# A graph network on one core: layer norm and split moved beside the second sparse product, the carry loop's merge and last variance moved, ELU with one Exp

### What does this kernel compute?

```python
x = layernorm(x + gcn(x))     # two products with A, a 512 wide MLP between them
x = layernorm(x + gine(x))    # A x plus the sum of relu(edge_attr @ We + be), MLP, batch norms
x = layernorm(x + sage(x))    # two products with A
h = x
for l in range(3):            # PNA layers
    msg = concat(h[src], h[dst]) @ Mw.T + Mb
    mx, mn, mean, var = segment max, min, mean and variance of msg over dst
    agg = concat(mx, mn, sqrt(var), var)
    u = concat(h, agg, agg * logd / 4, agg * 4 / logd) @ Uw.T + Ub
    h = elu(layernorm(leaky_relu(batchnorm(u) @ mix.T + mix_b) + h) * g + b)
x = layernorm(x + h)
```

### Which lines change?

The second product writes the first layer norm and the three parts of its result into slots 3 to 5 of `hs` while it runs, three blocks at a time, and the third product reads slots 3 to 5. DVE's side of c = 1 is written out instead of a loop (`unroll`); ACT's loop has its first turn peeled. `carry_edges` (the scan) runs behind the last block. The turns of the selection matrix and their copies move ahead of the second product, beside its split, in groups of five. In the layers the first merge goes behind pair 9 of the carry loop, the last block's variance is turned after pair 6 and taken in the U loop at b = 5. In the ELU, x = max(y, Exp(min(y, 0)) - 1), with a small Exp ahead of the wait for `s_rstd`.

```diff
-        def beside_edges(eng, c, body, group):
+        def beside_edges(eng, c, body, group, normal=None, unroll=False):
+            def turn(i, edges, past):
                 for s in range(3):
+                    if past:
+                        normal(i - 1, s)
                     if body is not None:
                         body(3 * i + s, s, i)
-                    group(3 * i + (first + s), s, i + before, EC)
+                    if edges:
+                        group(3 * i + (first + s), s, i + before, EC)
+                if normal is not None:
+                    normal(i, 3)
...
+            def normal_rows(i, part, n=3):
+                now = slice(3 * i, 3 * i + n)
+                if part == 3:
+                    dve.wait_ge(s_fin, 4 * (3 * i + n) + finished[0])
+                    for k in range(n):
+                        last = V.bn_aggr(row(mv, 3 * i + k), row(stats, 3 * i + k))
+                    last.then_inc(s_ln_stats, 1)
+                elif part == 0:
+                    dve.wait_ge(s_ln_std, i + 1)
+                    V.reciprocal(rstd[:, now], std[:, now]).then_inc(s_ln_rstd, 1)
+                    dve.wait_ge(s_ln_rstd, i + 1)
+                    for k in range(n):
+                        last = V.tensor_scalar(row(x, 3 * i + k), row(agg, 3 * i + k), row(mv, 3 * i + k)[:, 0:1],
+                                               rstd[:, ds(3 * i + k, 1)], ALU.subtract, ALU.mult)
+                    last.then_inc(s_ln_x, 1)
+                elif part == 1:
+                    dve.wait_ge(s_ln_hi, i + 1)
+                    V.tensor_tensor(agg[:, now, :], x[:, now, :], hs[:, now, 3, :], ALU.subtract).then_inc(s_ln_rest, 1)
+                else:
+                    dve.wait_ge(s_ln_mid, i + 1)
+                    V.tensor_tensor(hs[:, now, 5, :], agg[:, now, :], hs[:, now, 4, :], ALU.subtract).then_inc(s_ln_lo, 1)
...
+                elif c == 1:
+                    beside_edges(dve, c, take, edge_chain, normal_rows, True)
+                    carry_edges()
+                    normal_rows(NB // 3, 3, 1)
+                    for s in range(3):
+                        normal_rows(NB // 3, s, 1)
+                    dve.wait_ge(s_ln_lo, NB // 3 + 1)
...
-            layer_norm(None, 2)
-            by_groups(normalized(x, agg))
-
-            split(2, x, 0)
+            dve.sem_inc(s_rows, 2)
...
-                for i in range(PAIRS):
...
-                take_part(NB - 1)
-                dve.wait_ge(s_own, PAIRS * l + PAIRS)
-                dve.wait_ge(s_vu, NB * l + (NB + 1))
...
+                    if i == PAIRS - 4:
+                        for part in range(4):
+                            merge(0, part)
                 for b in range(NB):
+                    if b == GB:
+                        take_part(NB - 1)
+                        dve.wait_ge(s_vu, NB * l + (NB + 1))
...
-                        upper = told_by(V.tensor_scalar(agg[:, past, :], agg[:, past, :], 0.0, -1.0, ALU.max, ALU.add))
+                        V.scalar_tensor_tensor(x[:, past, :], g[:, past, :], -1.0, agg[:, past, :], ALU.add,
+                                               ALU.max).then_inc(s_grp, 1)
                     if i < NG:
                         dve.wait_ge(s_dve, scaled)
-                        V.tensor_tensor(agg[:, now, :], agg[:, now, :], on_group(4), ALU.add).then_inc(s_y, 1)
-                    if 1 <= i <= NG:
-                        dve.wait_ge(s_dve, upper)
-                        V.tensor_tensor(x[:, past, :], agg[:, past, :], g[:, past, :], ALU.add).then_inc(s_grp, 1)
+                        shifted = told_by(V.tensor_tensor(agg[:, now, :], agg[:, now, :], on_group(4), ALU.add))
                     if i >= 2 and l + 1 < LAYERS:
                         take_g(l + 1, i - 2)
+                    if i < NG:
+                        dve.wait_ge(s_dve, shifted)
+                        V.tensor_scalar(g[:, now, :], agg[:, now, :], 0.0, None, ALU.min).then_inc(s_y, 1)
...
+            def normal_rows(i, part, n=3):
+                now = ds(3 * i, n)
+                if part == 0:
+                    act.wait_ge(s_ln_stats, i + 1)
+                    A.activation(std[:, now], mv[:, now, 1:2].rearrange("p b s -> p (b s)"), ACT.Sqrt,
+                                 bias=eps[:, 0:1]).then_inc(s_ln_std, 1)
+                    act.wait_ge(s_ln_x, i + 1)
+                    A.copy(hs[:, now, 3, :], x[:, now, :]).then_inc(s_ln_hi, 1)
+                elif part == 1:
+                    act.wait_ge(s_ln_rest, i + 1)
+                    A.copy(hs[:, now, 4, :], agg[:, now, :]).then_inc(s_ln_mid, 1)
+
+            split(1, g, 0, between=copy_sel)
+            beside_edges(act, 1, None, edge_features, normal_rows)
...
                 root_of(told(5), std[:], mv[:, :, 1], 0)
+                A.activation(cstd[:], ones[:, 0:1], ACT.Exp)
                 act.wait_ge(s_rstd, l + 1)
...
-                    A.activation(g[:, at, :], agg[:, at, :], ACT.Relu, scale=-1.0).then_inc(s_neg, 1)
-                    act.wait_ge(s_neg, NG * l + (i + 1))
-                    A.activation(g[:, at, :], g[:, at, :], ACT.Exp, scale=-1.0).then_inc(s_e, 1)
+                    A.activation(g[:, at, :], g[:, at, :], ACT.Exp).then_inc(s_e, 1)
...
                         mm = T_.matmul(bank(2 + i % 4)[:, j * 2 * D:(j + 1) * 2 * D], agg[:, 2 * i + j, :], carry[:],
                                        start=True, stop=True, skip_group_check=True)
                     mm.then_inc(s_carry_mm, 1)
-                turn_var(NB - 1)
+                    if i == PAIRS // 2:
+                        turn_var(NB - 1)
                 var_products(NB - 1)
```

More of the change, by code:

```diff
@@ L436, in beside_edges @@
                 group(EG - 1, 1, sum(ETURNS), EL)
-                if body is not None:
+                if unroll:
+                    for i in range(ETURNS[c], NB // 3):
+                        turn(i, False, True)
+                elif body is not None or normal is not None:
                     with eng.Fori(ETURNS[c], NB // 3) as i:
-                        for s in range(3):
-                            body(3 * i + s, s, i)
+                        turn(i, False, normal is not None)
+            if normal is not None:
+                for s in range(3):
+                    normal(NB // 3 - 1, s)
             if body is not None:
@@ L962, in _ @@
             by_groups(normalized(x, agg))
[L964 removed]
+            split(2, x, 0)
             gather_sums(3, plus(x), times(rdeg))
@@ L1148, in merge @@
                             ins_.then_inc(s_merged, 1)
-                for part in range(4):
-                    merge(0, part)
+                dve.wait_ge(s_vu, NB * l + NB)
+                for i in range(PAIRS):
+                    at = slice(2 * i, min(NB, 2 * i + 2))
+                    ps = bank(2 + i % 4).rearrange("p (b s f) -> p b s f", b=2, s=2)[:, 0:at.stop - at.start]
+                    dve.wait_ge(s_carry_mm, PAIRS * l + i + 1)
+                    V.tensor_tensor(own_max[:, at, :], ps[:, :, 0, :], g[:, at, :], ALU.max)
+                    V.tensor_tensor(own_min[:, at, :], ps[:, :, 1, :], g[:, at, :], ALU.min).then_inc(s_own, 1)
+                    if i == PAIRS - 4:
+                        for part in range(4):
+                            merge(0, part)
                 for b in range(NB):
+                    if b == GB:
+                        take_part(NB - 1)
+                        dve.wait_ge(s_vu, NB * l + (NB + 1))
                     if b % GB < 4 and b // GB + 1 < NG:
@@ L1379, in _ @@
             root_of(12, std[:], mv[:, :, 1], 0)
-            split(3, x, 0, groups=2 * NG)
+            split(2, x, 0, groups=NG)
             turned_blocks(2 * NB, 3 * NB, 3 * NB + 7, D)
-            split(4, g, 0, groups=3 * NG)
+            split(3, g, 0, groups=2 * NG)
             turned_blocks(3 * NB, 4 * NB, 4 * NB + 7, D)
@@ L1659, in _ @@
                     mm.then_inc(s_mm, 1)
+            pe.wait_ge(s_sel, 1)
+            for i in range(NG):
+                if i >= 2:
+                    pe.wait_ge(s_sel_copy, i - 1)
+                for j in range(GB):
+                    at, b = 1024 * (i % 2) + j * P, GB * i + j
+                    mm = T_.transpose(psum[:, at:at + P], ft2[:, b * P:(b + 1) * P], identity[:])
+                mm.then_inc(s_sel_turned, 1)
+            pe.wait_ge(s_sel_copy, NG)
             pe.wait_ge(s_hs, 10)
```

85 lines of the change are left out of this document (48 added, 37 removed).

### What did one profiled run look like?

The page is one execution under the profiler, slowest core; times in us unless marked ns, Lnnn a source line. Parts: engine busy times, 40 slices in busy tenths (PEclk is TensorE's granted clock), DMA queues, the critical chain, the costliest instruction groups (busy, mean ns, idle before and its releaser), DMA issues.

```text
span 3275.9 us, 50241 instructions
## 1 busy us (share of the span) xinstructions
PE 2326.1 (71%) x11873; PEld 1324.6 (40%) x11874; DVE 2187.6 (67%) x6860; ACT 670.6 (20%) x1441; POOL 1277.6 (39%) x1321
## 2 busy tenths in 40 slices
PE   7988869989697889765555666655567676665681
PEld 3434325575354456433333344333334433333351
DVE  8877776637525342766666777666667776666676
ACT  0234551151203010300000025111111430111113
POOL 4000000000200000277777624777776077777740
PEclk9999989999798889887777788777778787777796
DMA  3112346626552435365555505556554065555621
GB/s 131 60 80 110 130 158 228 222 69 229 183 169 82 150 126 195 110 214 196 195 191 194 168 26 177 195 194 194 194 194 140 13 216 194 194 197 193 201 78 40
DMA packets 151695, 510.14 MB, mean 156 GB/s; under 512 B 32178, under 2 KB 51280, under 8 KB 150720
## 3 DMA queue, kind: packets, MB, share of 16 engines
q1 hardware_dynamic: 94254, 348.65, 30.2%
q0 software_dynamic: 43536, 93.43, 10.7%
q10 hardware_dynamic: 13826, 67.12, 5.1%
HBM read 278.95 MB, written 230.13 MB: 155 GB/s over the span
## 4 chain that ended last, share of the span: by engine, by line
PE 29%; DVE 24%; issue 17%; POOL 15%; DMA 9%; ACT 4%; DVEq 3%; ACTq 0%; POOLq 0%
POOL rows_g L638 15%; PE psum L1576 10%; PE psum L1523 8%; DMA rows_g<-a_dram,idx_now 8%; DVE run L820 4%; DVE run L1091 3%; PE psum L1810 2%; DVE run L1088 2%; PE psum L1789 1%; PE psum L1532 1%; DMA at_part<-part_now 1%; DVE var_tmp L1030 1%; DVE onehot_key L749 1%; DVE x L860 1%; ACT agg L1461 1%
## 5 line engine op out<-in xcount | busy, mean ns | idle before, releaser
L638 POOL DMA_INDIRECT rows_g<-a_dram,idx_now x1173 | 1142.0, 974 | 1019.9 <-DMA a_dram<-g 663.4
L1576 PE MATMUL psum<-hs,slab 128*128 128x384 bf16 x6600 | 1154.3, 335 | 87.5 <-issue 45.2
L1576 PEld LDWEIGHTS psum<-hs,slab 128*128 128x128 bf16 x6600 | 666.4, 101 | 599.5 <-issue 200.1
L1088 DVE SCALAR_TENSOR_TENSOR run<-run,mask_pt,rows_g 128x128 f32<-128x128 f32 x1170 | 405.2, 346 | 379.8 <-DMA rows_g<-a_dram,idx_now 333.3
L1091 DVE SCALAR_TENSOR_TENSOR run<-run,mask_pt,rows_g 128x128 f32<-128x128 f32 x1170 | 402.8, 344 | 0.0
L1749 PE MATMUL psum<-identity,std_now 128*128 128x128 f32 x75 | 33.8, 451 | 504.5 <-ACT std_now L1420 504.5
L1523 PE MATMUL psum<-onehot_key,onehot_lane 128*128 128x512 bf16 (+1 forms) x1968 | 356.6, 338 | 42.9 <-issue 26.1
L749 DVE TENSOR_SCALAR onehot_key<-key_row,key_at 128x1600 bf16<-128x1600 f16 x492 | 309.3, 629 | 0.0
L1420 ACT ACTIVATE std_now<-var_now,eps 128x128 f32<-128x128 f32 x75 | 30.1, 401 | 1244.6 <-DVE var_now L1050 1244.6
L1523 PEld LDWEIGHTS psum<-onehot_key,onehot_lane 128*128 128x128 bf16 x1968 | 157.9, 99 | 224.2 <-DVE onehot_key L749 40.0
L827 DVE TENSOR_REDUCE agg<-psum 128x384 f32 (+1 forms) x125 | 69.5, 556 | 247.8 <-PE psum L1596 244.7
(11 more groups left out here) (312 smaller groups left out, 2780.0 us busy)
## 6 DMA issues: line engine op xcount, KB each, us to landing
slab<-at_part SPq DMA_DIRECT2D x200, 800.0 KB, 4.5
scan_dram<-run SPq DMA_DIRECT2D x291, 512.0 KB, 2.9
at_part<-part_now ACTq DMA_DIRECT2D x50, 800.0 KB, 3.7
sums_dram<-run ACTq DMA_DIRECT2D x43, 576.0 KB, 2.9
rows_g<-a_dram,idx_now POOLq DMA_INDIRECT x1173
rows_g<-in_attr SPq DMA_DIRECT2D x43, 148.5 KB
a_dram<-g SPq DMA_DIRECT2D x15, 320.0 KB, 2.5
agg<-sel_dram SPq DMA_DIRECT2D x3, 1600.0 KB, 8.2
```

Of the source, the lines that this page charges most:

```text
L638: nc.gpsimd.indirect_dma_start(rows_g[:, slot, j, :], None, a_dram, bass.IndirectOffsetOnAxis(ap=idx_now[:, slot, j:j + 1], axis=0)).then_ ...
L1088: V.scalar_tensor_tensor(at[:, 0:D], before[:, 0:D], mark, rows, ALU.add, ALU.max).then_inc(s_run, 1)
L1576: T_.matmul(ps[:, 0:3 * D], counts[:, k * P:(k + 1) * P], hs[:, k, at:at + 3, :].rearrange("p s f -> p (s f)"), start=(k == 0), stop=False ...
```

### What were the times without the change?

| | |
|---|---|
| runs (us) | 3285.32, 3277.6, 3277.7; median 3277.7 |
| profiled execution, own time / span (us) | 3277.68 / 3275.9 |
| busy, share of the span | PE 2326.1 (71%), DVE 2187.6 (67%), POOL 1277.6 (39%), ACT 670.6 (20%) |
| mean granted PE clock | 0.845 of full speed |

### Did it help?

The kernel now needs 0.54% less time.

The changed kernel takes **3262.6 us** (median of 5 runs, 3260.5 to 3265.7) against 3280.6 for the kernel before beside it (5 runs, 3277.6 to 3285.3): a ratio of 0.9946, 95% interval 0.9932 to 0.9961. So it is 12 to 18 us faster, somewhat more than the 0.3% that tell from no change. The forecast was 3266.7 in a range of 3251 to 3281. The profiled execution took 3262.6 us with a span of 3260.8, 15.1 less than before.

What follows compares the result with a forecast made beforehand. No engine was taken to bound the program, so the change was priced by stage: -15.1 (layer norm and split), -6.0 (carry loop) and +10.1 (ELU) sum to -11.0 against 3277.68, giving 3266.7 us, range 3251 to 3281.

Steps and rivals of the forecast that it cites:

- Split ahead of the second product: Ahead of the second product, five selection-matrix copies on ACT between the hi parts delay the split: +2.5 us, between 0 and 3.5.
- Edge turns: DVE beside the second product: written-out blocks save 2.2 a turn, the norm adds 3.4: +3.7 us, bounds -0.3 and +17.
- Behind the last block: From the last block's sum to the third product 8.3 us in place of 29.6: -21.3 us.
- A: Layer norm and split moved beside the second product: -15.1 us in sum, from -20 to +2.
- Part B: Carry loop of three layers, U loop begins 3.1 earlier, take costs 1.4: -2.0 a layer, -6.0 in all, -3 to -14.
- it may keep the upper clock: PE ahead of the U loop, idling 2.7 us in place of 5.02, may keep its higher clock: 1.5 us more.
- Part C: The reordered ELU: +12 between layers and -1.9 behind the last layer, +10.1 us in sum, from -5 to +16.
- The ring: ELU between layers: take_g of i-2 ahead of min of i closes a ring holding one group; +6 us per stage, 3.5 to 9.5.
- Behind the last layer: ELU behind the last layer, running alone: the last x ready 18.9 us after the old start, today 20.8: -1.9 us.
- The ring at the low clock throughout: Rival, ELU between layers: PE stays at the low clock, both stages lose 9; 3272.7 us in all; chance 0.2.
- The ring that does not bind: Rival, ELU between layers: takes find their product done, stages gain 1.5 each; 3251.6 us in all; chance 0.12.
- DVE that does not hide the layer norm: Rival, beside the edges: every hand-over to ACT and back stands on DVE's path, +31; 3294.0 us in all; chance 0.1.

Runs made afterwards that it cites:

- e6: Changed kernel with DVE's loop beside the first product written out as well: second product begins 214.1 us behind the first, not 223.7.
- e12: e8 plus e6's written-out loop, take_g one round later, and the Sqrt hand-over beside the second product ahead of the turn's last chain: ratio 0.9825.
- e5: The changed kernel again, unaltered, in a second session: 3265.9 us against 3277.9 for the kernel before, ratio 0.9964.
- e4: Changed kernel with the last block's take spread over b = 20 to 23 of the U loop instead of b = 5: 3256.2 us.
- e3: Changed kernel with min of group i ahead of take_g of group i-2 on DVE: 3249.6 us, both ELU stages between layers 29.0 us.
- e7: Changed kernel with 130 idle PE transposes behind the mix product of the first two layers: ELU stages between layers 34.6 and 37.4 us.
- e8: e3 and e4 together, plus ACT's copy ahead of the next normalizations and PE's turn of i ahead of product i-1: ELU stages 31.0 and 30.1 us.
- e9: Changed kernel with 165 idle PE transposes behind the mix product and more between turn and product: an ELU stage takes 31.2 us.

### Why was the prediction right, and where it was off?

**Split ahead of the second product: right.** +2.5 forecast, +2.44 measured; the copies between the hi parts stand on the path. The further 2.0 of that line is ahead of the change.

**Edge turns: the size was off.** A block of 6.0 and a turn of 18.1 + 3.4 = 21.5 were forecast; measured was a turn of 20.74. The norm's share came as forecast: 763.25 - 760.82 = 2.43 from the end of the turn's last chain to the next sum, the gap for the Sqrt in it, and 748.77 - 748.30 = 0.47 for each of two subtractions, 3.4 in all. The blocks were shorter than the rows behind the loop had said: 748.30 - 742.51 = 5.79, of which 1.84 ahead of the chain. From the first block's sum to that of the eighteenth, the six turns changed by +0.2 (834.44 - 718.98 before, 837.94 - 722.32 after) in place of +3.7. What lay outside them was not in the sum: the product's first 24 matmuls took 5.80 us in place of 6.67, so the first sum came 0.9 sooner, and from the eighteenth block's sum to PE's last block it took 1.3 less. So the stretch from the first matmul to PE's last block changed by -2.0. e6 and e12 show two sides of this: writing out pays by itself, and the hand-over stands on DVE's path.

**Behind the last block: right.** 8.3 forecast, 8.40 measured. The slabs were there, and no gather of `edge_sum` held PE, whose blocks then follow 4.28 us apart as before. Of the +1.1 up to layer 0, which the sum did not have, 0.6 lies in the third product's first 24 matmuls (6.60 us, before 6.03). A gave -17.9 in place of -15.1.

**Part B: half right.** The merge and the turned variance did what was said, and the U loop begins 4.1 us sooner a layer (3.1 forecast; 3.2 in e5, the same kernel). The take comes back whole, 1.7 (1.4 forecast); e4 shows that it need not. The step that failed is "it may keep the upper clock": the first four products take 2.93 us, as before. And 1.0 us a layer goes, behind the U loop, in the mix product's first matmuls: in the stretch ahead of them the granted clock was 0.69 in place of 0.95 (layer 0). That came in 13 of the 21 U loops of kernels with the take at b = 5, in none of the 6 without part B and once in 15 with the late take. Why the clock falls sooner there stays open.

**Part C: right in kind, 2.5 us too dear.** The normalizations begin 0.8 later behind the Sqrt (0.9 forecast). The ring stands as forecast: the rounds at the low clock are 7.1 and 5.2 us (7.4 and 5.4 forecast), the clock rises in the middle of the stage, and each stage lost 4.8 to 5.3 (forecast 6, bounds 3.5 to 9.5). Behind the last layer, where nothing is turned, the shorter ELU gives 2.5 (1.9 forecast). e3 shows that the order was the cause: the same instructions with min ahead end a stage in 29.0 us (before 29.3 and 30.3), so part C would have gained a little there instead.

**The rivals.** The ring at the low clock throughout: not in the changed kernel (in e7 it came up once, 37.4 us). The products of the changed kernel between layers 1 and 2 show the clock rise and fall within one stage:

```profile
2594.12 2.50 PE L1807 MATMUL psum<-w_M,ft 128*128 128x128 f32 x10 [3.61 <-ACT ft L1472]
...
2599.29 1.39 PE L1807 MATMUL psum<-w_M,ft 128*128 128x128 f32 x10 [1.82 <-ACT ft L1472]
...
2603.35 2.50 PE L1807 MATMUL psum<-w_M,ft 128*128 128x128 f32 x10 [1.60 <-ACT ft L1472]
...
2607.70 1.38 PE L1807 MATMUL psum<-w_M,ft 128*128 128x128 f32 x10 [0.78 <-ACT ft L1472]
```

The Trainium skill's rule that stood beside that rival (TensorE: Matmul & The Clock Gate, section HAM oscillation) says that an engine fed in bursts, with waits between them that are long enough, falls back in each; these rows and e7 agree with it in kind. That every burst starts low, they don't show. The ring that does not bind: no, DVE waits ahead of each take. DVE that does not hide the layer norm: no, the turn is 20.74 us and not 23 or more.

In sum, A came out 2.8 lower and C 2.5 lower than forecast and B 1.9 higher: -14.4 for the three parts in place of -11.0. That the total came so near is in part luck. The stage of the edge turns gave 5.7 us more than forecast and the U loops began 3.0 sooner in all, but what the sum had at nothing or too low took 7.9 back: 2.0 ahead of the split, 1.1 ahead of layer 0, 1.8 in the U loops and 3.0 behind them.

### What carries over to other kernels?

When an instruction is moved in the order of an in-order engine, write down what now stands behind its wait and follow that to the end: if the way comes back to the same instruction, count how many groups the ring holds; one more group in it was worth nearly 6 us of 35 here, and opening it on one engine can close it on another (e8). Work that must be put somewhere costs nothing only where its engine is not the bound: the same take cost 1.6 us at b = 5 and nothing spread over b = 20 to 23. Together with loops written out where DVE's small instructions bind, that gives a kernel of 3221.2 us (0.9825 of the kernel before, 0.9812 to 0.9839), more than three times the gain of the change.

### What did the runs show of the hardware that was not expected?

DVE's instructions beside the edges come further apart in the register loop than written out: a block of the second product takes 20.37 / 3 = 6.79 us in the loop and 5.79 written out, the norm's parts left aside; the lighter block of the first product 6.32 in the loop and no more than 6.0 written out, where PE binds. PE's granted clock changed more than once within one ELU stage of 35 us; it stayed at 1.00 in e9, where idle work filled the gaps, and fell in e7 within the first turn, ahead of which PE had idled 4.76 us. And the same code ahead of the first product took from 489.4 to 495.8 us in fourteen profiles, for which no row gave a reason.
